# Masked copies of t for sample 0, later spreads of the weight bounds, and all bounds of weight chunks 2 and 3 on ScalarE

**Profiler page.** One profiled execution on the slowest core, in us unless ns is written; L12 is line 12 of the kernel. 1 busy time (PEld: TensorE's weight loads), 2 busy tenths in 40 slices (PEclk: granted clock), 3 DMA queues, 4 the chain that ended last, 5 costly groups with the idle time before them and its releaser, 6 DMA issues.

```text
span 1620.6 us, 23458 instructions
## 1 busy us (share of the span) xinstructions
PE 1589.5 (98%) x8818; PEld 811.6 (50%) x8818; DVE 1193.5 (74%) x2112; ACT 373.2 (23%) x480; POOL 66.9 (4%) x82
## 2 busy tenths in 40 slices
PE   7789999999999999999999999999999999999998
PEld 5434555555555555555555555555555555555554
DVE  7787878777778777778777778777777777777761
ACT  3751212222212122212122212222212221212210
POOL 2100000000000000000000000000000000000000
PEclk9889999999999999999999999999999999999999
DMA  9601222101222101222201222201222211222110
GB/s 397 231 29 34 79 79 78 54 39 63 78 78 78 65 35 55 78 78 78 74 30 52 78 78 78 78 35 42 78 78 78 78 39 39 78 78 78 52 46 33
DMA packets 28101, 121.56 MB, mean 75 GB/s; under 512 B 3632, under 2 KB 5936, under 8 KB 22960
## 3 DMA queue, kind: packets, MB, share of 16 engines
q1 hardware_dynamic: 27504, 120.12, 20.2%
q10 hardware_dynamic: 576, 1.16, 0.2%
HBM read 87.11 MB, written 34.16 MB: 75 GB/s over the span
## 4 chain that ended last, share of the span: by engine, by line
PE 92%; DMA 2%; DVE 2%; issue 2%; ACT 1%; POOL 1%; ACTq 0%; DVEq 0%
PE out_ps L982 27%; PE out_ps L988 26%; PE out_ps L984 26%; PE conv_ps L962 10%; PE out_ps L1029 2%; DMA bst<-in_lb 1%; DMA b_parts_scratch<-bst 1%; ACT wst L463 1%; DVE wst L665 1%; PE t_ps L975 0%; DVE bsel L693 0%; PE out_ps L1013 0%; PE t_ps L977 0%; ACT conv_ps L453 0%; DVE yy_mem L619 0%
## 5 line engine op out<-in xcount | busy, mean ns | idle before, releaser
L984 PE MATMUL out_ps<-wst,yt_mem 128*128 128x512 f16 x1984 | 589.3, 378 | 0.0
L982 PE MATMUL out_ps<-wst,yt_mem 128*128 128x512 f16 x1984 | 588.8, 378 | 0.0
L988 PE MATMUL out_ps<-wst,yt_mem 128*128 128x512 f16 x1984 | 588.7, 378 | 0.0
L984 PEld LDWEIGHTS out_ps<-wst,yt_mem 128*128 128x128 f16 x1984 | 192.3, 97 | 235.4
L627 DVE SCALAR_TENSOR_TENSOR yy_mem<-yy_mem,yb 128x256 f32<-128x256 f32 x240 | 105.7, 482 | 241.8 <-ACT yy_mem L418 241.8
L988 PEld LDWEIGHTS out_ps<-wst,yt_mem 128*128 128x128 f16 x1984 | 158.5, 97 | 175.6
L982 PEld LDWEIGHTS out_ps<-wst,yt_mem 128*128 128x128 f16 x1984 | 160.7, 97 | 153.9
L418 ACT ACTIVATE yy_mem<-conv_ps,es 128x512 f32<-128x512 f32 x120 | 82.4, 687 | 555.0 <-PE conv_ps L962 550.3
L411 ACT ACTIVATE xsp<-yy_mem,scl 128x1024 f16<-128x1024 f32 x120 | 137.8, 1149 | 292.1 <-DVE yy_mem L607 292.1
L611 DVE SCALAR_TENSOR_TENSOR xsp<-yy_mem,scl,xsp 128x1024 f16<-128x1024 f32 x120 | 153.7, 1281 | 57.0 <-ACT xsp L411 57.0
L962 PE MATMUL conv_ps<-xsp,g_sp 128*128 128x256 f16 x1440 | 176.6, 272 | 2.0 <-DVE yy_mem L619 2.0
(11 more groups left out here) (102 smaller groups left out, 860.6 us busy)
## 6 DMA issues: line engine op xcount, KB each, us to landing
xq<-in_xq SPq DMA_DIRECT2D x32, 1026.5 KB, 6.5
wst<-in_xr SPq DMA_DIRECT2D x62, 512.0 KB, 3.9
out<-wst SPq DMA_DIRECT2D x62, 512.0 KB, 2.6
wst<-in_wt SPq DMA_DIRECT2D x8, 2048.0 KB, 32.1
bst<-b_parts_scratch SPq DMA_DIRECT2D x18, 64.0 KB, 2.8
yy_mem<-in_xr SPq DMA_DIRECT2D x2, 512.0 KB, 9.4
out<-yy_mem SPq DMA_DIRECT2D x2, 512.0 KB, 2.9
xsp<-in_g SPq DMA_DIRECT2D x1, 768.0 KB, 5.2
```

Of the source, the lines that this page charges most:

```text
L982: nc.tensor.matmul(out_ps[:, c, :], yh, w_part(c, k, 0), start=(k == 0), stop=False)
L984: nc.tensor.matmul(out_ps[:, c, :], yh, w_part(c, k, 1), start=False, stop=False)
L988: nc.tensor.matmul(out_ps[:, c, :], yl, w_part(c, k, 0), start=False, stop=False)
```

**Timings so far.**

| | before |
|---|---|
| median of 3 runs | 1621.28 us (1620.48 to 1621.41) |
| profiled execution: its time, its span | 1622.67 us, 1620.6 us |
| PE busy | 1589.5 us (98%) |
| DVE busy | 1193.5 us (74%) |
| ACT busy | 373.2 us (23%) |
| POOL busy | 66.9 us (4%) |

**Computes.**

```python
def cond(x, c, weight, c_weight, bias):
    out = lax.conv_general_dilated(x, weight, (1,), [(4, 4)], feature_group_count=4)
    return out + jnp.einsum('nd,od->no', c, c_weight)[:, :, None] + bias[None, :, None]

def ffn(x, weight, bias, lora_A, lora_B, starts):
    y = jnp.einsum('bsd,od->bso', x, weight) + bias
    seg = jnp.searchsorted(starts, jnp.arange(x.shape[0]), side='right') - 1
    idx = jnp.clip(seg - 1, 0, 2)
    lo = jnp.einsum('bsr,bor->bso', jnp.einsum('bsd,brd->bsr', x, lora_A[idx]), lora_B[idx])
    return y + jnp.where((seg > 0)[:, None, None], lo, 0.0)

out = x + ffn(cond(x, cond_128, ...), ...)     # float32
```

**Patch.** For sample 0 the mask of the adapters goes onto `t`: ScalarE writes three masked copies of the transposed `t` (`tt0`), and `lora_first` multiplies each with its adapter's unscaled rows of `bst`, three products for each chunk instead of one. VectorE no longer selects `bsel` for sample 0. The scaling of `bst` by the weight scales, needed from sample 1 on, goes from VectorE to ScalarE. The spreads stand later in TensorE's program (k of 8, 13 and 14 instead of 2, 3 and 3), the transpose of `t` goes from chunk 3 to chunk 2, and the first adapter products from k = 11 to k = 6 of chunk 3. `MAX_U` of chunks 2 and 3 goes from 2 to 0: ScalarE takes all eight units' bounds. GpSimd clears `bst` after the low parts of sample 1 instead of ahead of them. ScalarE's last two high parts of chunk 0 and its first bound of chunk 1 change places with the scaling of two convolution groups. The first two evictions of sample 0 go ahead by two pairs of splits.

```diff
--- before.py
+++ after.py
@@ -56,7 +56,7 @@
 SKEW = 2
 PIECES = 2
 PIECE_U = UNITS_C // PIECES
-MAX_U = [4, 4, 2, 2]
+MAX_U = [4, 4, 0, 0]
 
 
 LORA_ROWS = [(0, 1, 1), (16, 2, 1), (32, 1, 2), (48, 2, 2), (64, 3, 1), (96, 1, 3)]
@@ -108,6 +108,7 @@
         ctxb = sb("ctxb", [P, GROUPS, N], F32)
         t_stack = sb("t_stack", [P, P], BF16)
         tt = sb("tt", [P, P], BF16)
+        tt0 = sb("tt0", [P, ADAPTERS, P], BF16)
         eye = sb("eye", [P, P], BF16)
         eye32 = sb("eye32", [P, P], F32)
         ones = sb("ones", [P, P], F32)
@@ -215,6 +216,7 @@
         diag_ready = sem("diag_ready")
         spread_done = sem("spread_done")
         wb_ready = sem("wb_ready")
+        bst_scaled = sem("bst_scaled")
 
         block = ctx.enter_context(nc.Block())
 
@@ -372,10 +374,10 @@
             nc.gpsimd.tensor_copy(b_part[:, 1, :], b_raw).then_inc(pool_chain, 1)
             pool.wait_ge(pool_chain, 3)
             nc.gpsimd.tensor_tensor(b_part[:, 2, :], b_raw, b_part[:, 1, :], ALU.subtract).then_inc(b_parts, 1)
+            for g in range(GROUPS):
+                low_y(1, 1, g)
             pool.wait_ge(s_bscr, 16)
             nc.gpsimd.memset(bst[:].bitcast(F32), 0.0).then_inc(bst_zero, 1)
-            for g in range(GROUPS):
-                low_y(1, 1, g)
             col(xcol(0))
             def spread_x_max(n, par):
                 c = xcol(par)
@@ -437,6 +439,24 @@
                 if not isinstance(n, int) or n >= 1:
                     act.wait_ge(out_done, 4 * n)
                 nc.scalar.activation(tt[:], tt_ps[:, 0:P], ACT.Identity).then_inc(tt_ready, 1)
+
+            def copy_t_first():
+
+                act.wait_ge(tt_done, 1)
+                for a in range(ADAPTERS):
+                    m = b_mask[:, 0:1, a:a + 1].rearrange("p n a -> p (n a)")
+                    last = nc.scalar.activation(tt0[:, a], tt_ps[:, 0:P], ACT.Identity, scale=m)
+                last.then_inc(tt_ready, 1)
+
+            bst4 = bst[:].rearrange("p (a j s) -> p a j s", a=ADAPTERS, j=CHUNKS)
+
+            def scale_bst(j):
+
+                if j == 0:
+                    act.wait_ge(ws_ready, CHUNKS)
+                    act.wait_ge(out_done, CHUNKS)
+                nc.scalar.activation(bst4[:, :, j, :], bst4[:, :, j, :], ACT.Identity,
+                                     scale=scl[:, WX[j]:WX[j] + 1]).then_inc(bst_scaled, 1)
 
             def bound_w(j, i):
 
@@ -479,14 +499,16 @@
             scale_y(0, 0, 3)
             for i in range(sums(1)):
                 bound_w(0, i)
-            for u in range(UNITS_C):
+            for u in range(UNITS_C - 2):
                 high_w(u)
 
             act.wait_ge(sc_ready, 1)
             scale_y(1, 1, 0)
-            bound_w(1, 0)
+            high_w(UNITS_C - 2)
             act.wait_ge(gl_ready, 1)
             scale_y(1, 1, 1)
+            high_w(UNITS_C - 1)
+            bound_w(1, 0)
             act.wait_ge(al_ready, 1)
             act.wait_ge(t_done, 1)
             high_y(1, 1, 0)
@@ -502,12 +524,14 @@
                 for i in range(PIECE_U):
                     if j + 1 < CHUNKS:
 
-                        for k in ((2 * i, 2 * i + 1) if i < 2 else (2 + i,)):
-                            bound_w(j + 1, k)
+                        bound_w(j + 1, 2 * i)
+                        bound_w(j + 1, 2 * i + 1)
                     for u in range(2):
                         high_w(j * UNITS_C + 2 * i + u)
-                        if (j, i, u) == (3, 2, 0):
-                            copy_t(0)
+                        if (j, i, u) == (1, 2, 0):
+                            copy_t_first()
+            for j in range(CHUNKS):
+                scale_bst(j)
             high_x(2, 0, 0)
 
             def step(n, par, warm=False):
@@ -667,12 +691,6 @@
                                                scl[:, WX[j]:WX[j] + 1], wst16[:, 2 * u * UNIT:(2 * u + 1) * UNIT],
                                                ALU.mult, ALU.subtract).then_inc(wl_ready, 1)
 
-            bst4 = bst[:].rearrange("p (a j s) -> p a j s", a=ADAPTERS, j=CHUNKS)
-
-            def scale_bst(j):
-
-                link(nc.vector.tensor_scalar(bst4[:, :, j, :], bst4[:, :, j, :], scl[:, WX[j]:WX[j] + 1], None, ALU.mult))
-
             def chunk_out(n, par, c):
                 h = c // 2
                 dve.wait_ge(out_done, 4 * n + c + 1)
@@ -686,6 +704,8 @@
                 bst3 = bst[:].rearrange("p (a s) -> p a s", a=ADAPTERS)
                 for a in adapters:
                     settle()
+                    if isinstance(n, int) and n == 1 and a == 0:
+                        dve.wait_ge(bst_scaled, CHUNKS)
                     m = b_mask[:, bass.ds(n, 1), a:a + 1].rearrange("p n a -> p (n a)")
                     if a == 0:
                         link(nc.vector.tensor_scalar(bsel[:], bst3[:, 0, :], m, None, ALU.mult))
@@ -841,14 +861,8 @@
                     if j + 1 < CHUNKS and i == PIECE_U - 1:
                         w_bound(j + 1)
                     low_w(j * UNITS_C + 2 * i + 1)
-                    if (j, i) == (2, 3):
-
-                        dve.wait_ge(s_bst, 16 * (len(LORA_ROWS) * ADAPTERS + 3))
-                        select_b(0)
-                        dve.wait_ge(bsel_ready, 1)
                     if (j, i) == (3, 0):
                         x_max(2, 0)
-                    if (j, i) == (3, 2):
                         for c in range(2):
                             chunk_out(0, 0, c)
                 if j + 1 < CHUNKS:
@@ -858,8 +872,6 @@
             x_scales(2, 0, X_PMAX)
             dve.wait_ge(s_store[1], 16)
             combine_x(2, 0, 0)
-            for j in range(CHUNKS):
-                scale_bst(j)
             low_x(2, 0, 0)
 
             def step(n, par, warm=False):
@@ -999,13 +1011,15 @@
             def dense_first(c, spreads={}, t_at=None, lora_at=None):
 
                 for k in range(KT):
+                    if k == t_at:
+                        pe.wait_ge(ws_ready, c)
+                        transpose_t(0)
                     if k in spreads:
+                        if t_at is not None:
+                            pe.wait_ge(tt_ready, 1)
                         spread_max(spreads[k])
-                    if k == t_at:
-                        pe.wait_ge(ws_ready, CHUNKS)
-                        transpose_t(0)
                     if k == lora_at:
-                        lora(0, [0, 1])
+                        lora_first([0, 1])
                     u = c * UNITS_C + k // UNIT_K
                     if u % PIECE_U == 0 and k % UNIT_K == 0:
                         pe.wait_ge(s_wraw[u // PIECE_U], 16)
@@ -1021,10 +1035,21 @@
                     pe.wait_ge(tt_ready, n)
                 nc.tensor.transpose(tt_ps[:, 0:P], t_stack[:], eye[:]).then_inc(tt_done, 1)
 
+            def lora_first(chunks):
+
+                pe.wait_ge(tt_ready, 1)
+                pe.wait_ge(s_bst, 16 * (len(LORA_ROWS) * ADAPTERS + 3))
+                for c in chunks:
+                    for a in range(ADAPTERS):
+                        last = nc.tensor.matmul(out_ps[:, c, :], tt0[:, a],
+                                                bst[:, a * L + c * CHUNK:a * L + (c + 1) * CHUNK], start=False,
+                                                stop=(a == ADAPTERS - 1))
+                    last.then_inc(out_done, 1)
+
             def lora(n, chunks):
 
                 pe.wait_ge(tt_ready, n + 1)
-                pe.wait_ge(bsel_ready, n + 1)
+                pe.wait_ge(bsel_ready, n)
                 for c in chunks:
                     nc.tensor.matmul(out_ps[:, c, :], tt[:], bsel[:, c * CHUNK:(c + 1) * CHUNK], start=False,
                                      stop=True).then_inc(out_done, 1)
@@ -1065,12 +1090,12 @@
             last.then_inc(t_done, 1)
             pe.wait_ge(wsum_ready, sums(1))
             conv_raw(1)
-            dense_first(1, {2: SPREAD_W[1]})
+            dense_first(1, {8: SPREAD_W[1]})
             pe.wait_ge(wsum_ready, sums(2))
-            dense_first(2, {3: SPREAD_W[2]})
             pe.wait_ge(eye_ready, 1)
-            dense_first(3, {3: SPREAD_W[3]}, t_at=8, lora_at=11)
-            lora(0, [2, 3])
+            dense_first(2, {13: SPREAD_W[2]}, t_at=2)
+            dense_first(3, {14: SPREAD_W[3]}, lora_at=6)
+            lora_first([2, 3])
             steps(pe, step)
```

**Predicted.** TensorE was taken as the limit after a start-up of about 119 us in which it is not. Sample 1 released 10.5 us earlier, less 3 us for clock, was put at about 7.3 us: 1614.0 us, range 1610.5 to 1618.0.

**Outcome.** The kernel needs nearly the same time, 0.27% less.

| | before | after |
|---|---|---|
| median of 20 runs | 1622.04 us | 1617.87 us |
| ratio | | 0.9973 (95% interval 0.9967 to 0.9980) |
| span of the profiled execution | 1620.6 us | 1617.0 us |
| PE busy | 1589.5 us | 1589.2 us |
| DVE busy | 1193.5 us | 1184.2 us |

The kernel became faster by 0.27%, 4.2 us between the medians. The forecast was 7.3 us, to 1614.0 us with a range of 1610.5 to 1618.0; the measured time lies 0.13 us inside the upper end of that range. One of the twenty runs before took 5951.28 us; without it the median is 1621.97 us.

A forecast was written before the change was run, and what follows sets the result against it.

The forecast's parts named there:

- Release of sample 1: End of sample 0's start-up: bound of chunk 3 near 98, first split near 102, sample 1 released near 108.2, not 118.7 us.
- Its last sum: Total saving: sample 1 released 10.5 us earlier, 3 us taken off for a lower clock, given as about 7.3 us.
- GpSimd's clearing put behind: Start-up: VectorE's transposes no longer wait 5.78 us for GpSimd, whose clearing of bst now follows; 2.5 us of it counted.
- ScalarE's added bounds: Start-up, ScalarE: four more bounds cost near 4.8 us in all, and the masked copies an estimated 0.8 us.
- Clock after the wait: First microseconds of sample 1: TensorE, having idled some 6 us, runs at a lower clock; 3 us taken off.
- The failed step: After the start-up TensorE is the limit, so what the start-up saves or costs should reach the end whole.
- The slower case that was named: ScalarE falls further behind; chunk 3 and sample 2's convolution come late, costing 10 us: 1625 us; slower given 0.05.

**Why the prediction was right in its sum for the start-up and too high in its total.**

- **Main cause.** Sample 1 starts 10.8 us earlier (107.90 against 118.74 us). Three parts of the change do it: TensorE runs on where it waited for bounds and is done with sample 0 at 102.0 us, so that it no longer holds up sample 1; the selection of B, 5.5 us, is out of VectorE's chain ahead of the scale of weight chunk 3, of which 2.2 us are left at the first split, as the bound comes 3.4 us later; and the two evictions that release sample 1 stand ahead of four splits that were ahead of them, 5.0 us more. Against the kernel before, the change has a ratio of 0.9973; with the selection put back alone it was 1.0008 (1623.47 us), with the spreads put back early alone 0.9996 (1622.03 us): without either of them the gain is gone. What the place of the evictions is worth at the end, no run shows. But only 4.2 us of the 10.8 reach the end, since a second chain, from VectorE's maximum of x of sample 3 through GpSimd's reduction over the partitions to sample 2's convolution, moved by 4 us only. With that maximum taken earlier alone the kernel took 1613.56 us, ratio 0.9941, some 5 us less again.
- **Release of sample 1: right.** The forecast put the bound of chunk 3 near 98 us, the first split near 102 and the release of sample 1 near 108.2; they came at 97.98, 101.76 and 107.76 (106.36 and 1.40). Its last sum was loose: 10.5 us less 3 are 7.5, and it gave about 7.3.
- **GpSimd's clearing put behind: about right.** The forecast counted 2.5 us; the bound of chunk 1 came at 59.04 instead of 61.72, 2.7 us. VectorE lost 2.15 us again right behind it, where an operation beside the clearing took 2.49 us instead of 0.34.
- **ScalarE's added bounds: right as a cost.** The forecast counted 4.8 us of bounds and 0.8 of copies on ScalarE against the gain; the three copies took 0.86 us. With two bounds of each of the chunks 2 and 3 given back to VectorE the bound of chunk 3 came 3.6 us earlier and the kernel took 1614.84 us, ratio 0.9957 instead of 0.9973, with overlapping intervals.
- **Clock after the wait: right.** The forecast took off 3 us for a lower clock at the start of sample 1. Its first two steps, each of six products of 512 columns and two of the adapter, took 5.23 us (107.90 to 113.13) where two took 2.69 us before (118.74 to 121.43), 2.5 us lost.
- **The failed step: that what the start-up saves reaches the end whole.** It treated TensorE as the only limit from sample 1 on. It had no term for the engines that TensorE waits for inside sample 1. There the third convolution group of sample 2, which TensorE does between the products of sample 1, waited 2.3 us, the fourth 0.5 us longer than before, and behind it the clock was low again, which cost 1.7 us (19.80 us instead of 18.12 from the fourth group to the next sample's first). Together with the 2.5 us above, 10.8 less 2.5, 2.5, 0.5 and 1.7 is 3.6 us, the difference of the spans. (The second 2.5 is the third group's lead falling from 8.30 to 5.84 us.)
- **It could be read beforehand.** Before the change the fourth group already waited 2.04 us for VectorE in sample 1, and ScalarE waited 3.38 us for GpSimd's low part at 150.72. A chain that already makes the limiting engine wait has no slack: what starts earlier beside it waits longer, unless that chain moves too. And the diff shows that the evictions change places with splits, while the maximum stays behind them all.
- **The slower case that was named** (ScalarE falls behind, 1625 us) did name the convolution of sample 2 as the place, but the wrong engine: with the scaling of `bst`, the adapters' rows, taken off ScalarE again the kernel did not become faster (1620.74 us, ratio 0.9984 against 0.9973), and with the maximum moved and ScalarE's work as it was it did.

**What to carry to other kernels.**

When a start-up is shortened, follow every chain that the next stage waits for, not only the one to its first instruction: the stage gains what the least moved chain gains. A wait of the limiting engine in the profile before, even a short one, marks such a chain. Work that changes places within one engine's order brings forward what waits for it, not what stands behind both (here the evictions came 7.2 us earlier and the maximum behind them 4.0). A slow operation at the head of an in-order queue (here 13.45 us on GpSimd for a maximum over partitions, done by 144.17 us and used at 165.29) should be issued where the queue has nothing else to do.

**What the runs showed of the hardware.**

- GpSimd's maximum over partitions of one column held its queue for 13.45 to 15.79 us from the copy ahead of it to the next instruction, in the six traces where that instruction stood ready. The kernel's other way, a product of a diagonal with ones on TensorE and a maximum by VectorE, took 1.15 us from the diagonal to the gathered maximum in the kernel after (59.24 to 60.39).
- An operation of VectorE ran long beside GpSimd's clearing of memory. Before, and then after, the first operation of the adapter's selection, and the clearing after:

```profile
63.92 0.34 DVE L706 TENSOR_SCALAR asel<-a_sp,lmask 128x512 f16<-128x512 f16 x1
```

```profile
60.94 2.49 DVE L726 TENSOR_SCALAR asel<-a_sp,lmask 128x512 f16<-128x512 f16 x1
```

```profile
60.63 2.66 POOL L380 MEMSET bst<- 128x3072 f32 x1
```

  VectorE's operation ends at 63.43, just after the clearing at 63.29. With the spreads early it began 0.3 us later in the clearing, took 2.18 us and again ended just behind it (63.81 against 63.66). The Trainium skill, "GPSIMD Engine Reference", section "8. Key points", says that GpSimd shares its memory interfaces with VectorE and that instructions in a two-port mode or with two inputs contend; the trace agrees in that an f16 operation with one input of 512 elements waited out nearly the whole clearing, but no row here shows whether it ran in a two-port mode.
- TensorE's clock came back within one start of a sample: products at 1.01 us a pair until 113.13, 0.59 us from there, after an idle time of 5.89 us. The Trainium skill, "TensorE: Matmul & The Clock Gate", section "What's actually happening", says that the throttled state is the default and activity releases it; the trace agrees, with its two levels of 1.2 and 2.4 GHz (in the kernel before, granted 0.50 from 110 to 115 us and 1.00 from 120 on). Shorter waits did it unevenly: two of 2.29 and 2.58 us in the kernel after, two of 3.13 and 2.58 with two bounds back on VectorE, and one of 2.08 with the spreads early were followed by the lower level; two of 1.34 and 2.58 with the selection back, one of 2.04 before and one of 1.07 with the maximum earlier were not.
